# One wait less on GpSimd: the low part of the context is computed without waiting for the last normalise

### Which function is being tuned?

```python
def layernorm(x):                      # eps = 1e-5, no scale, no shift
    return (x - x.mean(-1)) / sqrt(x.var(-1) + eps)

# x: (4, 512, 512), ctx: (4, 512, 256), Wq, Wk: (128, 256)
q = ctx @ Wq.T + bq                    # 4 x 512 x 128
k = ctx @ Wk.T + bk
attention = softmax(q @ k.T)           # 4 x 512 x 512
x = x + layernorm(x) @ attention.T

# gate_w, up_w: (2048, 512), down_w: (512, 2048), each a cubic spline
# through about 8,000 control points, evaluated at every weight
h = layernorm(x)
x = x + (silu(h @ gate_w.T) * (h @ up_w.T)) @ down_w.T
```

### What was edited?

On GpSimd, `split_ctx(b)` loses its wait for the normalised rows of all batches before b. The waits for ScalarE's high parts stay, and so do the two subtractions and their place in GpSimd's order, behind `add_xm` of the same attention.

```diff
                 def split_ctx(b):
-                    pool.wait_ge(s["xn2_done"], NT * b)
                     for c in range(CTX // P):
                         pool.wait_ge(s["ctx_hi"], CTX // P * (b - WHOLE) + c + 1)
                         G.tensor_tensor(cl[:, c], ctxT[:, c], ch[:, c].bitcast(f32), ALU.subtract).then_inc(s["ctx_split"], 1)
```

### What does the profiler show before the change?

One profiled execution on the slowest core, in us unless ns is written; L12 is line 12 of the kernel. 1 busy time (PEld: TensorE's weight loads), 2 busy tenths in 40 slices (PEclk: granted clock), 3 DMA queues, 4 the chain that ended last, 5 costly groups with the idle time before them and its releaser, 6 DMA issues.

```text
span 260.3 us, 3785 instructions
## 1 busy us (share of the span) xinstructions
PE 244.4 (94%) x1408; PEld 172.0 (66%) x1408; DVE 192.9 (74%) x344; ACT 124.9 (48%) x221; POOL 125.3 (48%) x139
## 2 busy tenths in 40 slices
PE   7879739998899999999999999999999999999995
PEld 3223136865377767896876678968766789686694
DVE  0599996798877797876777978767779787574433
ACT  3036543324469673343697633536877333364320
POOL 0397818376465651450566614505656141087800
PEclk9968977999999999999999999999999999999999
DMA  6799208000360000002480000023700000220004
GB/s 186 281 428 418 123 4 296 26 0 3 122 283 0 3 0 1 3 0 81 138 346 1 3 0 0 3 81 106 300 3 0 0 3 0 81 83 0 4 0 161
DMA packets 7362, 23.22 MB, mean 89 GB/s; under 512 B 1200, under 2 KB 2480, under 8 KB 5936
## 3 DMA queue, kind: packets, MB, share of 16 engines
q1 hardware_dynamic: 7344, 22.98, 23.3%
HBM read 18.78 MB, written 4.19 MB: 88 GB/s over the span
## 4 chain that ended last, share of the span: by engine, by line
PE 69%; DVE 18%; ACT 3%; POOL 3%; DMA 2%; issue 2%; SPq 1%; DVEq 0%; POOLq 0%; ACTq 0%
PE bank L1406 12%; PE bank L1409 11%; PE bank L1451 9%; PE bank L1423 4%; PE bank L1458 4%; DVE prod L921 4%; PE bank L1306 3%; DVE xl L933 3%; PE bank L1262 3%; PE bank L1350 3%; PE bank L1351 3%; PE bank L1355 3%; PE bank L1237 3%; DVE bst L880 3%; DMA power<-in_g_power 2%; PE bank L1368 2%
## 5 line engine op out<-in xcount | busy, mean ns | idle before, releaser
L1180 POOL TENSOR_TENSOR ih<-inter,ones 128x512 fp32r<-128x512 f32 x64 | 64.9, 1041 | 55.3 <-DVE inter L1011 55.3
L1011 DVE TENSOR_TENSOR inter<-inter,bank 128x512 f32<-128x512 f32 x64 | 43.6, 686 | 15.4 <-ACT inter L817 15.2
L817 ACT ACTIVATE inter<-bank 128x512 f32<-128x512 f32 x64 | 37.9, 597 | 23.2 <-PE bank L1409 23.2
L1451 PEld LDWEIGHTS bank<-d_r,ih 128*128 128x128 f32 x256 | 31.0, 191 | 8.3 <-issue 4.2
L1451 PE MATMUL bank<-d_r,ih 128*128 128x192 f32 x256 | 32.9, 277 | 0.0
L785 ACT ACTIVATE prob<-bank,nmr,rstd 128x512 f32<-128x512 f32 x16 | 12.2, 778 | 31.1 <-PE bank L1355 18.7
L1406 PE MATMUL bank<-xh,gate_r 128*128 128x512 f32 x64 | 26.8, 419 | 0.1
L1350 PE MATMUL bank<-ph,xh 128*128 128x512 f32 x64 | 25.5, 399 | 0.5 <-ACT prob L785 0.5
L1409 PE MATMUL bank<-zg,up_v 102*128 102x512 f32 x64 | 25.5, 399 | 0.0
L1406 PE MATMUL bank<-xh,up_r 128*128 128x512 f32 x64 | 25.4, 397 | 0.0
L1409 PE MATMUL bank<-zg,gate_v 102*128 102x512 f32 x64 | 25.1, 393 | 0.0
(11 more groups left out here) (117 smaller groups left out, 462.5 us busy)
## 6 DMA issues: line engine op xcount, KB each, us to landing
x<-in_x SPq DMA_DIRECT2D x4, 1024.0 KB, 5.7
xT<-in_xT SPq DMA_DIRECT2D x4, 1024.0 KB, 7.7
out<-x SPq DMA_DIRECT2D x16, 256.0 KB, 2.0
ctxT<-in_ctxT SPq DMA_DIRECT2D x4, 512.0 KB, 6.6
rd<-in_d_r SPq DMA_DIRECT2D x2, 768.0 KB, 6.8
knots<-in_d_knot SPq DMA_DIRECT2D x1, 1280.0 KB, 12.3
d_coef<-in_d_coef SPq DMA_DIRECT2D x1, 1024.0 KB, 14.9
d_pt<-in_d_node SPq DMA_DIRECT2D x1, 1024.0 KB, 16.2
```

The source lines that it names most:

```text
L817: nc.scalar.activation(inter[:, m], gbank[m % 2][:], ACT.Silu).then_inc(s["silu_done"], 1)
L1011: V.tensor_tensor(inter[:, m], inter[:, m], ubank[m % 2][:], ALU.mult).then_inc(s["mult_done"], 1)
L1180: G.tensor_tensor(ih[:, m], inter[:, m], ones[:, 0].broadcast_to([P, TOK]), ALU.mult).then_inc(s["ih_done"], 1)
L1451: mm(in_blocks(out_bank(b, t)[:], i // CLS), ih[:, m, t * P:(t + 1) * P], d_r[:, i], start=m == 0, stop=False, skip_group_check=True)
```

### How fast was the old version?

| | |
|---|---|
| measured, median of 3 (lowest to highest) | 262.12 us (261.68 to 263.08) |
| the profiled execution, its own time | 262.12 us |
| its span in the profile | 260.3 us |
| TensorE (PE) busy | 244.4 us, 94% |
| VectorE (DVE) busy | 192.9 us, 74% |
| ScalarE (ACT) busy | 124.9 us, 48% |
| GpSimd (POOL) busy | 125.3 us, 48% |
| chain that ended last, by engine | PE 69%, DVE 18%, ACT 3%, POOL 3%, DMA 2% |

### Faster or slower?

New time over old: 1.0066, so slower.

| | before | after |
|---|---|---|
| measured, median (lowest to highest), 20 runs each | 262.16 us (260.99 to 264.06) | 263.85 us (262.17 to 265.24) |
| ratio, 95% interval | 1 | 1.0066 (1.0044 to 1.0088) |
| span of the profiled execution | 260.3 us | 261.7 us |

The account below looks back on a forecast made before the run. The prediction took TensorE to bound the kernel in this stretch; a held normalise would make it stand 0.8 to 1.0 us per site. Sum: 262.12 + 2 x 1.0 = about 264.1 us, range 262.3 to 266.5.

Parts of the forecast that it names:

- No gain from the removed wait: Both sites, GpSimd: starting the subtractions at about 112.54 instead of 113.21 gains nothing; low parts unneeded before the next stage.
- GpSimd gets in first: Both sites: without the wait the subtractions start at about 112.54 instead of 113.21, just ahead of VectorE's last normalise.
- The rival: Both sites: normalise takes the port first, subtraction stands behind it, 262.1 us; chance of within 0.5%: 0.22.
- VectorE stands until GpSimd's instruction is over: Both sites: normalise held from 112.58 until the first subtraction ends at about 113.80; read from a cast's extra 1.08 us.
- Only the first of the two subtractions holds it: Both sites: normalise waits for the first subtraction only, ending at 114.1 to 114.35; TensorE stands 0.8 to 1.0 us per site.
- The alternative: Both sites: both subtractions pass ahead, normalise ends near 115.4, 2 us per site, 266.2 us; no separate chance given.
- The other term: Before TensorE's transposes: the normalise ends 0.24 us before TensorE wants it, slack subtracted from the delay.
- The first term: Normalise on VectorE: after the first subtraction ends at about 113.80 it takes up to 0.55 us, ending 114.1 to 114.35.
- the forecast sum of 2 x 1.0: Whole kernel: two sites at 1.0 us each of TensorE standing, added to 262.12, giving about 264.1 us.

### Why was the prediction right, with two terms that cancelled?

**The main cause.** The removed wait had kept GpSimd's subtractions behind the last normalise. Without it the first subtraction starts 0.07 us ahead of the normalise, VectorE stands until it is over, and the normalise takes 1.49 us instead of 0.55. TensorE wants its output at that moment and transposes 0.92 us later, twice in a run, with only TensorE's own work behind it: 1.85 us in the traces, 1.69 us in the medians (263.85 against 262.16). The forecast was 264.1 us. With the two subtractions made one instruction of 2.36 us the normalise took 2.57 and the kernel 266.4 us; with the same subtractions cut into eight pieces of 0.46 us the normalise took 0.67 and the kernel 262.43, beside 262.37 for the kernel before.

**No gain from the removed wait: held.** The low parts were said to be needed by nobody before the next stage. With the subtractions cut into eight pieces GpSimd starts as early as in the changed kernel, and the time is that of the kernel before (262.43 us, ratio 1.0000, 0.9976 to 1.0023).

**GpSimd gets in first: held.** The forecast had the subtraction start at GpSimd's preceding instruction's end, just ahead of the normalise. The traces have 112.05 and 112.12 at the first site, 165.47 and 165.54 at the second. This is no matter of chance: the normalise needs the result of that preceding GpSimd instruction, and starts 0.04 us after its end (112.58 after 112.54 in the kernel before, 112.12 after 112.08 in the kernel after), while the subtraction follows it on its own engine. In all four kernels that were run without the wait the subtraction is 0.07 us ahead at both sites. The rival, that the normalise goes first and nothing changes, occurred at none of these eight.

**VectorE stands until GpSimd's instruction is over: held.** It had been read from a maximum in the kernel before, a cast of 1503 ns where the median is 426. The stand grows with the length of the instruction in front, as three lengths show: 0.46, 1.27 and 2.36 us give a normalise of 0.67, 1.49 and 2.57, always about 0.2 more. The Trainium skill, SBUF — State Buffer, section "Who interferes with whom", says of GpSimd and a VectorE instruction in a two-port performance mode, which by the same section `tensor_scalar` can enter: "Whoever issues first gets the shared pair for the whole instruction; the other **fully blocks** (not throttle)." The trace agrees, with a normalise (a `tensor_scalar`) of 2.57 us behind an instruction of 2.36; the mode that it ran in is not shown.

**Only the first of the two subtractions holds it: held.** The alternative was both in a row, 2 us per site and 266.2 us. The normalise ended at 113.61, while the pair ran until 114.73, so it got in between them. With both made one instruction the loss was what that alternative had: 2.00 us per site, 266.4 us.

**The terms of the sum: two were off, and cancelled.** The forecast put the end of the normalise 0.3 to 0.55 us behind GpSimd's first subtraction, and its sum took the upper end. In the traces it needed 0.28 to 0.29 us: the normalise ended at 113.61 and the first subtraction at 113.32 (112.05 plus 1.27), and behind the long subtraction it was 115.07 against 114.79. The cast from which the stand had been read already had this number. This row is from the kernel before, the cast alone; it ends at 116.01, 0.28 us after GpSimd's 115.73:

```profile
114.51 1.50 DVE L992 CAST xh<-prob 128x512 fp32r<-128x512 f32 x1 [1.38 <-ACT prob L793]
```

The other term was 0.24 us of slack, from the normalise's end at 113.13 to the transposes at 113.37 in the chain of waits, and there was practically none: in the timeline of the kernel before the transposes start at 113.21, 0.08 behind the normalise, while the last matmuls in front of them are still draining. The delay of the normalise, 0.94 us (1.49 less 0.55), came through to TensorE as 0.92 and 0.93. The first term made the forecast loss about 0.26 us per site too large, the second about 0.22 us too small. That the forecast sum of 2 x 1.0 lies so near the 1.85 of the traces is luck in part. (The range per site was written as 0.8 to 1.0 us; its own terms give 0.73 to 0.98.)

**It is the waiting on TensorE that costs: shown in the stretch, not by the time.** With eight matmuls put ahead of the transposes the normalise still took 1.50 us, but the stretch was 0.08 us longer than with the wait instead of 0.93. The medians of those two kernels, 262.92 and 262.10 us, stand further apart than that; in their profiled executions 0.85 us of difference lies before the stage, where both run the same instructions, and why is not fully known.

### What carries over to other kernels?

A wait that orders two engines without any data between them may be what keeps an off-path instruction from starting just ahead of a critical one; before it is taken out, look in the trace for an instruction of the second engine whose maximum is far above its median, and at what the first engine was doing then. Where GpSimd must work beside a critical VectorE instruction, short instructions bound the harm: eight pieces cost GpSimd 1.2 us more (3.91 against 2.68) and the kernel nothing that could be measured. Here GpSimd's own next instruction was always ahead of the VectorE instruction that waited for GpSimd's last one, by 0.07 us at all eight sites without the wait. And a gap in the chain between an instruction's end and the matmul behind it isn't slack until the timeline has shown that TensorE's next instruction could not have begun sooner.

### What else the runs showed of the hardware

Not every VectorE instruction stands beside a GpSimd one. In the kernel before, its 64 multiplications with one operand in PSUM take 675 to 690 ns, although many run beside GpSimd's conversions; but the subtraction with both inputs in SBUF takes 680 ns in the median and 1151 at most. Four of these in a row began at 94.77, in the tail of a conversion that ended at 95.37 (94.33 plus 1.04), and the first of them took 1.15 us. The lines are from the kernel before: first the instructions of each of the two lines (minimum/median/maximum, first and last start), then the timelines of GpSimd and VectorE, and the first of the four subtractions by itself:

```profile
L1011 DVE TENSOR_TENSOR inter<-inter,bank x64: 675/687/690, 73.0 to 244.0; 128x512 f32<-128x512 f32 x64
```

```profile
L933 DVE TENSOR_TENSOR xl<-xT,xh x16: 677/680/1151, 22.7 to 202.1; 128x512 fp32r<-128x512 f32 x16
```

```profile
94.33 1.04 POOL L1180 TENSOR_TENSOR ih<-inter,ones 128x512 fp32r<-128x512 f32 x1 [0.20 <-DVE inter L1011]
...
94.77 2.96 DVE L933 TENSOR_TENSOR xl<-xT,xh 128x512 fp32r<-128x512 f32 x4
```

```profile
94.77 1.15 DVE L933 TENSOR_TENSOR xl<-xT,xh 128x512 fp32r<-128x512 f32 x1
```

The Trainium skill says in the same section of SBUF — State Buffer that a VectorE instruction with two SBUF inputs contends with a GpSimd instruction that reads SBUF, and that one with at most one SBUF input outside the two-port modes does not; these rows agree with both.

GpSimd loses time beside VectorE as well. Its second subtraction took 1.45 us at both sites of the kernel after, against 1.27 for the fastest; it began at 113.28, when the normalise was just getting in (minimum/median/maximum over the four):

```profile
L1067 POOL TENSOR_TENSOR pl<-ctxT,ph x4: 1274/1366/1451, 112.0 to 166.7; 128x512 fp32r<-128x512 f32 x4
```

The times of one kernel spread by about 1%, in part with the mean clock that TensorE was granted: of the 25 runs of the kernel before beside the experiments, the five at 0.980 took 260.9 to 261.33 us and the 18 at 0.974 took 261.38 to 263.46. A difference of half a microsecond can't be read from a few medians here, and had to be read from the stretch in the traces.
